# Gated transformer stack on eight cores: the cosine product of even items from SBUF, moved marks in VectorE's order, and residuals read from the shifted halves

## The chip, the cores and the metric

The kernel runs as one program on the 8 cores of one Trainium2 chip, in 32-bit floating point for almost all of its work. The metric is the device time of the slowest core in microseconds (us), the median of several executions. The engines of a core are called by the names that the profile uses: PE (TensorE), PEld (its weight loads), ACT (ScalarE), DVE (VectorE), POOL (GpSimd) and SP (the queue that issues most transfers).

## The reference

The input is x of 4 x 512 tokens of width 128. After a layer norm, one branch is an ordinary attention of 16 heads of width 8 through a latent of 32. The other branch is a stack of six layers; each layer is

```
x = local_attention(shift_tokens(x)) + x      # 16 heads of 64, windows of 32, l2-normed and rotated q and k
x = W2( a * gelu(gate) ) + x,  (a, gate) = layernorm(shift_tokens(x)) @ W1
```

`shift_tokens` moves the upper 64 of the 128 features by one token. The rotation is q * cos + swap(q) * sin, with scaled tables. The output is x + attention * silu(stack).

## The kernel before, in words

Two cores share a batch entry; each computes 288 final tokens and, for the layers before, the windows of 32 tokens that these need. A layer is cut into two parts by windows: the even part runs from window `layer` to window 8, and shrinks from 8 windows to 3; the odd part always has 6 windows. A part is cut into two items (`g` = 0 and 1, half of the 16 heads each). So there are 12 parts and 24 items; even items are the first of a part. A `slot` i handles scores and softmax of item i, prepares item i + 1, finishes item i - 1, and does a share of the feed-forward work of a neighbouring part.

Each engine goes through its slots in an order that is written by hand: `ORDER`, four strings per engine, of which slot i takes number i % 4. Slots 1 and 3 (i % 4) prepare an even item, slots 0 and 2 an odd one. The marks that matter here:

- PE: `Qa Qb`, `Ka Kb` project q and k into the PSUM tiles bQ and bK. `Va Vb` project v into bQ, over q. `Na Nb` sum the squares for the norms. `S0 S1` are scores, `O..` outputs, `Ya Yb` the output projection, `C` and `A` centre and variance of the layer norm, `H`, `D` the feed-forward products.
- ACT: `q` copies bQ to qE in SBUF with a scale (L753) and counts q_ev; `sq` squares bQ (L761) and counts sq_ok; `k`, `sk` do the same for k. `E` are the exponentials, `L` the logarithm and exponential that give 1 / deviation (L798, L800), `G`, `g`, `X` the gelu with its two table loads.
- DVE: `cq` multiplies q by the cosine table into qr (L982, read from bQ); `ck` multiplies kE by its table into kr (L985, both inputs in SBUF). `hq`, `hk` swap halves of the sine products (L993). `n` are the steps of the norms (L1000, L1006, L918, L921, L924, L1012), `d` those of the layer norm (L1082 to L1091), `t` and `T` transposes (L1033, L1053), `w` weighs scores (L1023) and takes their minimum, `G` gates the feed-forward (L1108), `s` the softmax sums.
- POOL: `uq`, `uk` multiply qE and kE by the sine table (L1259), `jq`, `jk` add them to qr and kr (L1268), `W` forms the weights of the scores (L1278), `n0`, `n1` normalise outputs (L1287).

Every engine works strictly in its order. PE's `value` waits for q_ev, sq_ok and the cosine, since v overwrites q in bQ; POOL's `jk` waits for `ck` and `hk`, `W` for the last step of `n`, and DVE's `w0` for `W`. Behind w0 stands `z`, which writes xa, the input of the next part's q.

The residual stream is held three times: xT, and the shifted copies xf (feed-forward input) and xa (attention input). `add_y` and `add_z` each write the upper and the lower half of the shifted copy, and then all of xT. In four even parts (`FIXED`, layers 0 to 3) `hold_start` multiplies one column of the copy by a flag, so that this column differs from xT.

Of the kernel before, what the change touches and what calls it, by code (L numbers as in the profile page):

```python
# [16 lines left out]
W = 32  # L17
# [4 lines left out]
NPAR = 5 + 2 * HN  # L22
# [46 lines left out]
    DVE=("T1 w0 cq w1 y t0 t1 hq hk d d d d n n ck s s T0+ G0+ n n n n",  # L69
# [3 lines left out]
    POOL=("n0 n1 uq uk jq jk n0+ W",  # L73
          "uq uk jq n1 jk W n0+",
          "n1 uq uk jq jk W n0+",
# [11 lines left out]
def gated_stack_kernel(nc, x, wq0, wl0, wk0, wv0, vec0, wog0, qkv, wo, par, w1, w2,  # L87
# [5 lines left out]
    with ctx:  # L93
# [94 lines left out]
        def sems(name, n=2):  # L188
            return [sem(f"{name}{k}") for k in range(n)]
# [22 lines left out]
            sem(n) for n in ("c_mm", "c_sq", "var_mm", "var_ln", "var_ex", "vr", "xn_ok", "hb_mm", "hb_ok"))  # L212
        ss_ln, ss_ex, mean_ok = (sem(n) for n in ("ss_ln", "ss_ex", "mean_ok"))
        h_mm, g_ok, h_ok, z_mm, z_add = sems("h_mm", HN), sems("g_ok", HN), sems("h_ok", HN), sem("z_mm"), sem("z_add")
        f_g, f_p, f_tr, f_o, st = (sem(n) for n in ("f_g", "f_p", "f_tr", "f_o", "st"))

        block = ctx.enter_context(nc.Block())
# [26 lines left out]
        def place(i):  # L244
            part, g = i // 2, i % 2
            return part, g, i % 2, *windows(part)

        def items_upto(part):
            return 2 * part + 2
# [125 lines left out]
        def _(pe):  # L375
# [50 lines left out]
            def value(i, half):  # L426
                part, g, _, ka, _, e = place(i)
                pe.wait_ge(q_ev, i + 1)
                pe.wait_ge(sq_ok[0], i + 1)
                pe.wait_ge(cos_ok[0], i + 1)  # L430
                for w in halves(ka, e, half):
                    for pp in range(2):
                        for hh in range(2):
                            r = 64 * pp + 32 * hh
                            o = mm(bQ[r:r + 32, 128 * (w - ka):128 * (w - ka) + 128].rearrange("p (k c) -> p k c", k=2),
                                   xa[:, W * w:W * w + W], slab[:, part // 2 % 2, GP * g + pp:GP * g + GP:2, 2, 64 * hh:64 * hh + 64])
                if half:
                    o.then_inc(v_mm, 1)
# [77 lines left out]
            def centre_x(part):  # L516
                _, qa, e = windows(part)
                keep_busy(part, 1)
                pe.wait_ge(xf_lo, part + 1)
                pe.wait_ge(xf_hi, part + 1)  # L520
                need(pe, z_add, part)
                mm(bF[1][:, 0:(e - qa) * W], centre, xf[:, W * qa:W * e]).then_inc(c_mm, 1)

            def variance(part):
                _, qa, e = windows(part)
                keep_busy(part, 1)
                pe.wait_ge(c_sq, part + 1)
# [188 lines left out]
        def _(act):  # L716
# [29 lines left out]
            def project(i, t):  # L746
                part, _, _, ka, _, e = place(i)
                n, src = (e - ka) * W, (bQ, bK)[t].rearrange("p (k t) -> p k t", k=GP)
                act.wait_ge((q_mm, k_mm)[t], i + 1)
                if t:  # L750
                    need(act, cos_ok[t], i)
                need(act, u_ok[t], i)
                act.activation((qE, kE)[t][:, :, 0:n], src[:, :, 0:n], ACT.Identity,  # L753
                               scale=scale(part // 2, t)).then_inc((q_ev, k_ev)[t], 1)
# [118 lines left out]
            for i in range(-1, ITEMS + 3):  # L873
                in_order(i, ORDER["ACT"], steps, begin, end)

            act.wait_ge(z_add, PARTS)
            act.activation(gate, xT[:, S - NQ:S], ACT.Silu).then_inc(f_g, 1)

        @block.vector
        def _(v):  # L880
# [105 lines left out]

            SWAP = [(i + 16) % 32 for i in range(32)]

# [66 lines left out]
            def hold_start(part, a, s, done):  # L1055
# [3 lines left out]
                col = a[64:128, W * START:W * START + 1]  # L1059
                v.tensor_scalar(col, col, flag_sb[64:128, 0:1], None, ALU.mult).then_inc(done, 1)  # L1060

            def add_y(part):
                _, qa, e = windows(part)
                n, c = (e - qa) * W, OFF + W * qa
                v.wait_ge(y_mm, part + 1)
                need(v, c_mm, part)
                fix = part in FIXED
                v.tensor_tensor(xf[64:128, W * qa + 1:W * e + 1], bF[0][64:128, 0:n], xT[64:128, c:c + n],
                                ALU.add).then_inc(yf if fix else xf_hi, 1)
                v.tensor_tensor(xf[0:64, W * qa:W * e], bF[0][0:64, 0:n], xT[0:64, c:c + n], ALU.add).then_inc(xf_lo, 1)  # L1070
                if fix:
                    hold_start(part, xf, yf, xf_hi)
                v.wait_ge(xf_hi, part + 1)
                v.wait_ge(xf_lo, part + 1)
                v.tensor_tensor(xT[:, c:c + n], bF[0][:, 0:n], xT[:, c:c + n], ALU.add).then_inc(y_add, 1)

            def deviations(part):
                _, qa, e = windows(part)
# [31 lines left out]

            def add_z(part):
                _, qa, e = windows(part)
                n, c, p = (e - qa) * W, OFF + W * qa, NPAR * (part // 2) + 4
                v.wait_ge(z_mm, part + 1)
                if part + 2 < PARTS:
                    fix = part in FIXED
                    if part % 2 == 0:

                        v.wait_ge(v_mm, items_upto(part + 1))
                    v.scalar_tensor_tensor(xa[64:128, W * qa + 1:W * e + 1], bF[1][64:128, 0:n], par_all[64:128, p:p + 1],  # L1120
                                           xT[64:128, c:c + n], ALU.add, ALU.add).then_inc(zf if fix else xa_hi, 1)
                    v.scalar_tensor_tensor(xa[0:64, W * qa:W * e], bF[1][0:64, 0:n], par_all[0:64, p:p + 1],
                                           xT[0:64, c:c + n], ALU.add, ALU.add).then_inc(xa_lo, 1)
                    if fix:
                        hold_start(part, xa, zf, xa_hi)
                    v.wait_ge(xa_hi, part + 3)
                    v.wait_ge(xa_lo, part + 3)
                v.scalar_tensor_tensor(xT[:, c:c + n], bF[1][:, 0:n], par_all[:, p:p + 1], xT[:, c:c + n],
                                       ALU.add, ALU.add).then_inc(z_add, 1)


            chains = {}
# [272 lines left out]
```

## Time and profile before

| | us |
|---|---|
| median of 3 executions | 488.18 (488.02 to 488.2) |
| the profiled execution | 488.58 |
| its span on the slowest core (core 5) | 486.8 |
| spans of the eight cores | 480.4 to 486.8 |
| busy: PE / DVE / ACT / POOL | 415.1 / 352.3 / 272.0 / 254.0 |

The span runs from the first to the last instruction of the slowest core; 1.8 us of the execution's time lie around it. Busy times are of core 5, whose trace is also used for all rows below unless they say otherwise.

### The profile page before, as it was taken

The numbers are of one execution on the slowest core, as the hardware profiler recorded it, in microseconds if no ns is written. First come the engines' busy times: TensorE is split into PE (matmuls) and PEld (weight loads), VectorE is DVE, ScalarE is ACT, GpSimd is POOL, SyncE is SP. The second block draws the span as 40 slices with busy tenths as digits, with TensorE's granted clock in tenths as the row PEclk, the third lists the DMA queues.
The fourth block names the chain that finished last, engine by engine and source line by source line (L and its number), as shares of the span: only waits on it lengthen the run. The fifth ranks groups of instructions, "written<-read, shape, count | busy, mean of one in ns | idle before, by whom it ended". The sixth has DMA issues, their size and how long they took to land.

```text
span 486.8 us, 20948 instructions; the slowest of 8 cores (480.4 to 486.8 us)
## 1 busy us (share of the span) xinstructions
PE 415.1 (85%) x8903; PEld 319.2 (66%) x8903; DVE 352.3 (72%) x870; ACT 272.0 (56%) x824; POOL 254.0 (52%) x183
## 2 busy tenths in 40 slices
PE   2786897887998989998989979889798897889885
PEld 1464322666876868877777768777677776777663
DVE  5549764485896994896878968779776787767843
ACT  3130357636557656657566675566745566475533
POOL 6353001455855854855738657377562766447520
PEclk9978589997999997999999999999999999999999
DMA  6763000011111111111111121111211112000000
GB/s 143 213 122 109 2 1 3 18 36 30 42 42 52 35 36 34 36 40 54 51 35 36 36 75 51 36 35 36 73 53 34 36 36 76 17 3 3 3 4 12
DMA packets 20268, 21.74 MB, mean 45 GB/s; under 512 B 2033, under 2 KB 18720, under 8 KB 20128
## 3 DMA queue, kind: packets, MB, share of 16 engines
q1 hardware_dynamic: 19960, 19.74, 14.6%
q8 instruction: 71, 1.16, 1.0%
q10 hardware_dynamic: 216, 0.66, 0.7%
q14 instruction: 21, 0.17, 0.1%
HBM read 18.67 MB, written 0.52 MB: 39 GB/s over the span
## 4 chain that ended last, share of the span: by engine, by line
PE 38%; DVE 26%; issue 14%; ACT 11%; POOL 7%; DMA 1%; ACTq 1%; SPq 0%; DVEq 0%; POOLq 0%
PE PS L377 38%; ACT temps L776 7%; POOL weights L1278 4%; DVE temps L993 3%; DVE qr L982 2%; POOL kr L1268 2%; DVE mx L1211 2%; ACT temps L761 2%; DVE root_t L918 2%; DVE temps L1033 2%; DVE temps L1023 2%; DVE kr L985 1%; DVE low L1026 1%; POOL qr L1268 1%; DVE ss_t L1000 1%
## 5 line engine op out<-in xcount | busy, mean ns | idle before, releaser
L1259 POOL TENSOR_TENSOR temps<-temps,rot_sb 128x768 f32<-128x768 f32 (+5 forms) x48 | 83.3, 1754 | 65.3 <-ACT temps L753 65.3
L776 ACT ACTIVATE temps<-temps,low 128x64 f32<-128x64 f32 x256 | 85.8, 340 | 39.9 <-DVE low L1026 39.8
L377 PE MATMUL PS<-xa,slab 128*128 128x192 f32 (+5 forms) x384 | 75.3, 348 | 6.2 <-DVE xa L1060 3.1
L377 PE MATMUL PS<-V,temps 32*32 32x64 f32 x4064 | 70.9, 216 | 5.8 <-DVE temps L1033 3.6
L377 PEld LDWEIGHTS PS<-V,temps 32*32 32x32 f32 x4064 | 60.0, 105 | 20.9 <-issue 11.5
L753 ACT ACTIVATE temps<-PS,par_all 128x768 f32<-128x768 f32 (+5 forms) x48 | 42.0, 874 | 56.4 <-PE PS L377 53.7
L377 PEld LDWEIGHTS PS<-xa,slab 128*128 128x128 f32 x384 | 64.5, 202 | 12.0 <-issue 8.6
L1268 POOL TENSOR_TENSOR kr<-kr,temps 128x768 f32<-128x768 f32 (+5 forms) x24 | 41.8, 1743 | 43.1 <-DVE kr L985 35.9
L1268 POOL TENSOR_TENSOR qr<-qr,temps 128x768 f32<-128x768 f32 (+5 forms) x24 | 42.9, 1788 | 26.9 <-DVE temps L993 26.8
L377 PE MATMUL PS<-slab,xa 128*32 128x128 f32 x1104 | 36.8, 283 | 16.7 <-DVE qr L982 16.7
L776 ACT ACTIVATION_READ_ACCUMULATOR temps<-temps,low 128x1 f32 x256 | 49.0, 191 | 0.0
L1278 POOL TENSOR_TENSOR weights<-rk_row,rn 128x768 f32<-128x768 f32 (+4 forms) x24 | 31.9, 1331 | 30.6 <-DVE rk_row L1012 30.6
L993 DVE STREAM_SHUFFLE temps<-temps 128x768 f32<-128x768 f32 (+5 forms) x48 | 46.9, 1001 | 0.0
L1287 POOL TENSOR_TENSOR oT<-oT,rd_row 128x384 f32<-128x384 f32 (+4 forms) x48 | 43.1, 908 | 5.8 <-DVE rd_row L1045 5.5
L982 DVE SCALAR_TENSOR_TENSOR qr<-PS,par_all,rot_sb 128x768 f32<-128x768 f32 (+5 forms) x24 | 23.5, 980 | 29.8 <-ACT temps L761 29.8
L377 PEld LDWEIGHTS PS<-slab,xa 128*32 128x32 f32 x1104 | 30.5, 113 | 20.8 <-issue 20.5
L377 PE MATMUL PS<-kr,qr 64*32 64x64 f32 (+1 forms) x2048 | 40.2, 225 | 0.7 <-POOL kr L1268 0.7
L377 PE MATMUL PS<-temps,const_sb 128*64 128x192 f32 (+5 forms) x384 | 38.8, 336 | 0.0
L761 ACT ACTIVATE temps<-PS 128x768 f32<-128x768 f32 (+5 forms) x48 | 37.4, 779 | 1.8 <-issue 1.8
L377 PEld LDWEIGHTS PS<-kr,qr 64*32 64x32 f32 x2048 | 32.3, 111 | 8.6 <-issue 6.8
L1023 DVE TENSOR_TENSOR temps<-PS,weights 128x384 f32<-128x384 f32 (+4 forms) x48 | 24.4, 509 | 18.3 <-POOL weights L1278 10.5
L377 PE MATMUL PS<-xc,w_sb 128*128 128x192 f32 (+9 forms) x144 | 29.6, 329 | 9.3 <-DVE xc L1091 7.0
(124 smaller groups left out, 701.3 us busy)
## 6 DMA issues: line engine op xcount, KB each, us to landing
slab<-qkv SPq DMA_DIRECT2D x40, 192.0 KB, 2.4
wo_sb<-wo SPq DMA_DIRECT2D x10, 256.0 KB, 2.9
w_sb<-w SPq DMA_DIRECT2D x6, 341.0 KB
slab<-qkv SPq DMA_DIRECT2D x1, 1536.0 KB, 11.6
rot_sb<-rot SPq DMA_DIRECT2D x1, 896.0 KB, 13.3
w_sb<-w SPq DMA_DIRECT2D x6, 128.0 KB
kst<-kst SPq DMA_DIRECT2D x2, 288.0 KB
wo_sb<-wo SPq DMA_DIRECT2D x1, 512.0 KB, 4.1
```

Of the source, the lines that this page charges most:

```text
L377: return pe.matmul(o, l, r, start=start, stop=stop, **k)
L753: act.activation((qE, kE)[t][:, :, 0:n], src[:, :, 0:n], ACT.Identity, scale=scale(part // 2, t)).then_inc((q_ev, k_ev)[t], 1)
L761: act.activation((sqq, sqk)[t][:, :, 0:n], src[:, :, 0:n], ACT.Square).then_inc(sq_ok[t], 1)
L776: n = act.activation(seg, seg, ACT.Exp, bias=low[:, par, p, w:w + 1], scale=-1.0, accum_out=psums[:, par, p, w:w + 1])
L918: v.tensor_tensor(t, a, r, ALU.mult).then_inc(s, 1)
L982: v.scalar_tensor_tensor(qr[par][:, :, 0:n], bQ.rearrange("p (k t) -> p k t", k=GP)[:, :, 0:n], scale, turn_by, ALU.mult, ALU.mult).then_i ...
L993: v.stream_shuffle(a, a, SWAP).then_inc(sh_ok[t], 1)
L1023: v.tensor_tensor(mine, bank(4 + p)[:, 0:64 * nq].rearrange("p (w c) -> p w c", c=64), weights[:, p, 0:nq, :], ALU.mult).then_inc(x_ok, 1)
L1259: pool.tensor_tensor((uq, uk)[t][:, :, 0:n], (qE, kE)[t][:, :, 0:n], rot_sb[:, 2 * t + 1:2 * t + 2, W * ka:W * e].broadcast_to([128, GP, n ...
L1268: pool.tensor_tensor(r, r, (uq, uk)[t][:, :, 0:n], ALU.add).then_inc(r_ok[t], 1)
L1278: pool.tensor_tensor(weights[:, :, 0:nq, :], rows, rn[:, par, 0:2, qa - ka:e - ka].unsqueeze(3).broadcast_to([128, 2, nq, 2 * W]), ALU.mul ...
L1287: pool.tensor_tensor(a, a, rd_row[:, par, p, 0:nq].rearrange("p w c -> p (w c)").unsqueeze(1).broadcast_to([128, 2, W * nq]), ALU.mult).th ...
```

## The change

Three things are changed. The cosine product of q of even items reads qE in SBUF instead of bQ and waits for q_ev instead of sq_ok; `value` of an even item no longer waits for it, and ACT's `q` waits for the cosine of the item before. In DVE's order `hk` goes behind the `d` and the first two `n` in slots 0 and 2, and `T1` behind `G2` in slots 1 and 3. In the 8 parts that are not FIXED the sums read the residual from the other shifted copy (in part 1 `add_y` still reads xT), and the third sum, that of all of xT, falls away; in the last two parts `add_z` writes xT alone, now in two halves instead of one operation.

```
-    DVE=("T1 w0 cq w1 y t0 t1 hq hk d d d d n n ck s s T0+ G0+ n n n n",
-         "G1 T1 G2 w0 z w1 cq t0 u hq n n hk ck t1 T0+ n n n n s s",
-         "T1 w0 cq w1 y t0 t1 hq hk d d d d n n ck s s T0+ G0+ n n n n",
-         "G1 T1 G2 w0 z w1 cq t0 hq n n hk ck t1 T0+ n n n n s s"),
+    DVE=("T1 w0 cq w1 y t0 t1 hq d d d d n n hk ck s s T0+ G0+ n n n n",
+         "G1 G2 T1 w0 z w1 cq t0 u hq n n hk ck t1 T0+ n n n n s s",
+         "T1 w0 cq w1 y t0 t1 hq d d d d n n hk ck s s T0+ G0+ n n n n",
+         "G1 G2 T1 w0 z w1 cq t0 hq n n hk ck t1 T0+ n n n n s s"),
...
+        xt_ok = sem("xt_ok")
...
+        def fixed_upto(part):
+            return sum(p in FIXED for p in range(part + 1))
...  value (PE)
-                pe.wait_ge(cos_ok[0], i + 1)
+                if i % 2:
+                    pe.wait_ge(cos_ok[0], i + 1)
...  centre_x and variance (PE)
-                need(pe, z_add, part)
+                need(pe, z_add, fixed_upto(part - 1))
+                if part + 1 < PARTS:
+                    pe.wait_ge(xa_lo, part + 2)
+                    pe.wait_ge(xa_hi, part + 2)
+                else:
+                    pe.wait_ge(xt_ok, 2)
-                pe.wait_ge(y_add, part + 1)
+                need(pe, y_add, fixed_upto(part))
...  project (ACT)
-                if t:
-                    need(act, cos_ok[t], i)
+                need(act, cos_ok[t], i)
...  cosine (DVE)
-                v.wait_ge((sq_ok[0], k_ev)[t], i + 1)
+                v.wait_ge(k_ev if t else sq_ok[0] if i % 2 else q_ev, i + 1)
-                if t == 0:
+                if t == 0 and i % 2:
-                    v.tensor_tensor(kr[g][:, :, W * ka:W * e], kE[:, :, 0:n], turn_by, ALU.mult).then_inc(cos_ok[t], 1)
+                    dst = kr[g][:, :, W * ka:W * e] if t else qr[par][:, :, 0:n]
+                    v.tensor_tensor(dst, (qE, kE)[t][:, :, 0:n], turn_by, ALU.mult).then_inc(cos_ok[t], 1)
...  add_y (DVE)
+            def halves_of(part, a, c, n, q):
+                if a is None:
+                    return xT[64:128, c:c + n], xT[0:64, c:c + n]
+                return a[64:128, q + 1:q + n + 1], a[0:64, q:q + n]
+                hi, lo_ = halves_of(part, None if fix or part < 2 else xa, c, n, q)
+                v.tensor_tensor(xf[64:128, q + 1:q + n + 1], bF[0][64:128, 0:n], hi, ALU.add).then_inc(yf if fix else xf_hi, 1)
+                v.tensor_tensor(xf[0:64, q:q + n], bF[0][0:64, 0:n], lo_, ALU.add).then_inc(xf_lo, 1)
                 if fix:
                     hold_start(part, xf, yf, xf_hi)
+                    v.wait_ge(xf_hi, part + 1)
+                    v.wait_ge(xf_lo, part + 1)
+                    v.tensor_tensor(xT[:, c:c + n], bF[0][:, 0:n], xT[:, c:c + n], ALU.add).then_inc(y_add, 1)
...  add_z (DVE): the same with xf as the source, into xa, or in the last two parts into both halves of xT (xt_ok)
```

## Rows read from the trace of the kernel before

**Rows 1.** The page, busy time, share of the span and instructions of each engine.

```profile
PE 415.1 (85%) x8903; PEld 319.2 (66%) x8903; DVE 352.3 (72%) x870; ACT 272.0 (56%) x824; POOL 254.0 (52%) x183
```

**Rows 2.** The cores: span and mean granted TensorE clock.

```profile
core 2: 480.4 us, clock 0.975
...
core 5: 486.8 us, clock 0.961
```

**Rows 3.** The waits: engine, line, waited for; us in total, times, longest.

```profile
DVE qr L982 <- ACT temps L761: 29.8, 12, 5.5
```

**Rows 4.** Timeline of ACT, slot 7: start, length, instruction, [idle before, releaser].

```profile
221.11 0.90 ACT L753 ACTIVATE temps<-PS,par_all 128x768 f32<-128x768 f32 x1 [0.84 <-PE PS L377]
221.91 0.80 ACT L761 ACTIVATE temps<-PS 128x768 f32<-128x768 f32 x1
```

**Rows 5.** Timeline of POOL, the same stretch.

```profile
222.09 3.62 POOL L1259 TENSOR_TENSOR temps<-temps,rot_sb 128x768 f32<-128x768 f32 x2 [4.25 <-ACT temps L753]
225.65 1.83 POOL L1268 TENSOR_TENSOR qr<-qr,temps 128x768 f32<-128x768 f32 x1
229.38 1.81 POOL L1268 TENSOR_TENSOR kr<-kr,temps 128x768 f32<-128x768 f32 x1 [1.89 <-DVE kr L985]
```

**Rows 6.** Timeline of DVE, the same stretch.

```profile
222.75 1.02 DVE L982 SCALAR_TENSOR_TENSOR qr<-PS,par_all,rot_sb 128x768 f32<-128x768 f32 x1 [1.85 <-ACT temps L761]
...
227.45 1.00 DVE L993 STREAM_SHUFFLE temps<-temps 128x768 f32<-128x768 f32 x1
228.35 0.94 DVE L985 TENSOR_TENSOR kr<-temps,rot_sb 128x768 f32<-128x768 f32 x1
...
230.17 1.05 DVE L918 TENSOR_TENSOR root_t<-root_a,rn 128x24 f32<-128x24 f32 x1
```

**Rows 7.** Timeline of PE, the same stretch: the value products of item 8.

```profile
223.91 1.52 PE L377 MATMUL PS<-slab,xa 128*32 128x128 f32 x48 [1.53 <-DVE qr L982]
```

**Rows 8.** Timeline of POOL, slot 9, between the joins of q and of k.

```profile
260.18 0.87 POOL L1287 TENSOR_TENSOR oT<-oT,rd_row 128x320 f32<-128x320 f32 x1
262.13 1.81 POOL L1268 TENSOR_TENSOR kr<-kr,temps 128x768 f32<-128x768 f32 x1 [1.09 <-DVE kr L985]
```

**Rows 9.** Timeline of DVE, slot 9: the cosine product of k.

```profile
261.12 0.94 DVE L985 TENSOR_TENSOR kr<-temps,rot_sb 128x768 f32<-128x768 f32 x1
```

**Rows 10.** Timeline of DVE, item 0: the cosine product of k.

```profile
27.92 1.94 DVE L985 TENSOR_TENSOR kr<-temps,rot_sb 128x1024 f32<-128x1024 f32 x1
```

**Rows 11.** Timeline of POOL: the joins of q of items 0 and 1.

```profile
28.73 3.35 POOL L1268 TENSOR_TENSOR qr<-qr,temps 128x1024 f32<-128x1024 f32 x1
...
102.09 2.35 POOL L1268 TENSOR_TENSOR qr<-qr,temps 128x1024 f32<-128x1024 f32 x1 [3.37 <-DVE temps L993]
```

**Rows 12.** Timeline of ACT, slot 6: the end of 1 / deviation.

```profile
209.17 0.36 ACT L800 ACTIVATE rstd<-rstd 128x192 f32<-128x192 f32 x1
```

**Rows 13.** Timeline of DVE, slot 6 and the start of slot 7.

```profile
208.60 1.06 DVE L993 STREAM_SHUFFLE temps<-temps 128x768 f32<-128x768 f32 x1
209.57 0.37 DVE L1082 SCALAR_TENSOR_TENSOR PS<-PS,rstd 128x192 f32<-128x192 f32 x1
...
211.34 0.95 DVE L985 TENSOR_TENSOR kr<-temps,rot_sb 128x768 f32<-128x768 f32 x1
...
216.99 0.56 DVE L1023 TENSOR_TENSOR temps<-PS,weights 128x384 f32<-128x384 f32 x1 [0.57 <-POOL weights L1278]
```

**Rows 14.** Timeline of POOL, slot 6: the weights.

```profile
215.41 1.47 POOL L1278 TENSOR_TENSOR weights<-rk_row,rn 128x768 f32<-128x768 f32 x1 [1.23 <-DVE rk_row L1012]
```

**Rows 15.** Timeline of DVE, slot 16: the first gating operation.

```profile
369.41 0.42 DVE L1108 SCALAR_TENSOR_TENSOR hid<-PS,hbias,hid 128x192 f32<-128x192 f32 x1 [0.83 <-ACT hid L826]
```

**Rows 16.** Groups by line on DVE: count, busy us, mean ns, idle before.

```profile
L1075 DVE TENSOR_TENSOR xT<-PS,xT 128x192 f32<-128x192 f32 (+4 forms) x12 | 4.0, 336 | 1.0
```

**Rows 17.** Timeline of DVE: the last residual sum, near the end.

```profile
481.67 0.42 DVE L1128 SCALAR_TENSOR_TENSOR xT<-PS,par_all,xT 128x192 f32<-128x192 f32 x1 [1.40 <-PE PS L377]
```

**Rows 18.** Timeline of PE, item 0: the value products.

```profile
26.90 3.64 PE L377 MATMUL PS<-slab,xa 128*32 128x128 f32 x64 [2.13 <-DVE qr L982]
```

More of the change, by code:

```diff
@@ L874, in _ @@
                 in_order(i, ORDER["ACT"], steps, begin, end)
-            act.wait_ge(z_add, PARTS)
+            act.wait_ge(xt_ok, 4)
             act.activation(gate, xT[:, S - NQ:S], ACT.Silu).then_inc(f_g, 1)
@@ L1060, in hold_start @@
                 v.tensor_scalar(col, col, flag_sb[64:128, 0:1], None, ALU.mult).then_inc(done, 1)
+            def halves_of(part, a, c, n, q):
+                if a is None:
+                    return xT[64:128, c:c + n], xT[0:64, c:c + n]
+                return a[64:128, q + 1:q + n + 1], a[0:64, q:q + n]
             def add_y(part):
                 _, qa, e = windows(part)
-                n, c = (e - qa) * W, OFF + W * qa
+                n, c, q = (e - qa) * W, OFF + W * qa, W * qa
                 v.wait_ge(y_mm, part + 1)
@@ L1067, in add_y @@
                 fix = part in FIXED
-                v.tensor_tensor(xf[64:128, W * qa + 1:W * e + 1], bF[0][64:128, 0:n], xT[64:128, c:c + n],
-                                ALU.add).then_inc(yf if fix else xf_hi, 1)
-                v.tensor_tensor(xf[0:64, W * qa:W * e], bF[0][0:64, 0:n], xT[0:64, c:c + n], ALU.add).then_inc(xf_lo, 1)
+                hi, lo_ = halves_of(part, None if fix or part < 2 else xa, c, n, q)
+                v.tensor_tensor(xf[64:128, q + 1:q + n + 1], bF[0][64:128, 0:n], hi, ALU.add).then_inc(yf if fix else xf_hi, 1)
+                v.tensor_tensor(xf[0:64, q:q + n], bF[0][0:64, 0:n], lo_, ALU.add).then_inc(xf_lo, 1)
                 if fix:
                     hold_start(part, xf, yf, xf_hi)
-                v.wait_ge(xf_hi, part + 1)
-                v.wait_ge(xf_lo, part + 1)
-                v.tensor_tensor(xT[:, c:c + n], bF[0][:, 0:n], xT[:, c:c + n], ALU.add).then_inc(y_add, 1)
+                    v.wait_ge(xf_hi, part + 1)
+                    v.wait_ge(xf_lo, part + 1)
+                    v.tensor_tensor(xT[:, c:c + n], bF[0][:, 0:n], xT[:, c:c + n], ALU.add).then_inc(y_add, 1)
             def deviations(part):
@@ L1112, in add_z @@
                 _, qa, e = windows(part)
-                n, c, p = (e - qa) * W, OFF + W * qa, NPAR * (part // 2) + 4
+                n, c, q, p = (e - qa) * W, OFF + W * qa, W * qa, NPAR * (part // 2) + 4
                 v.wait_ge(z_mm, part + 1)
[L1115 to L1125, printed above, removed]
+                fix = part in FIXED
@@ new lines, in add_z @@
+                if not fix:
+                    v.wait_ge(xf_hi, part + 1)
+                    v.wait_ge(xf_lo, part + 1)
+                hi, lo_ = halves_of(part, None if fix else xf, c, n, q)
+                last = part + 2 >= PARTS
+                if not last and part % 2 == 0:
+                    v.wait_ge(v_mm, items_upto(part + 1))
+                to_hi, to_lo = halves_of(part, None if last else xa, c, n, q)
+                v.scalar_tensor_tensor(to_hi, bF[1][64:128, 0:n], par_all[64:128, p:p + 1], hi,
+                                       ALU.add, ALU.add).then_inc(zf if fix else xt_ok if last else xa_hi, 1)
@@ L1126, in add_z @@
+                v.scalar_tensor_tensor(to_lo, bF[1][0:64, 0:n], par_all[0:64, p:p + 1], lo_,
+                                       ALU.add, ALU.add).then_inc(xt_ok if last else xa_lo, 1)
+                if fix:
+                    hold_start(part, xa, zf, xa_hi)
                     v.wait_ge(xa_hi, part + 3)
                     v.wait_ge(xa_lo, part + 3)
-                v.scalar_tensor_tensor(xT[:, c:c + n], bF[1][:, 0:n], par_all[:, p:p + 1], xT[:, c:c + n],
-                                       ALU.add, ALU.add).then_inc(z_add, 1)
+                    v.scalar_tensor_tensor(xT[:, c:c + n], bF[1][:, 0:n], par_all[:, p:p + 1], xT[:, c:c + n],
+                                           ALU.add, ALU.add).then_inc(z_add, 1)
```

## The prediction

> **What bounds the kernel now.** I read the page first. No engine fills the span; PE comes nearest with 85% [rows 1]. So the time is a chain that changes engines, and the next view was the chain of waits, to find where PE stands still: at the start of each part, where q has to be projected, scaled, squared and multiplied by the cosine before PE may overwrite bQ with v. The waits show it: in twelve places DVE idles 29.8 us in all for ACT's squares before the cosine of q [rows 3], one for each even item. The timelines of the four engines in one such place (slot 7, item 8) give the order in time: the copy to qE ends at 221.11 + 0.90 = 222.01, the squares at 222.71 [rows 4], the cosine runs from 222.75 for 1.02 [rows 6], and PE's value products start at 223.91 after 1.53 of idle [rows 7]. The reader should see what follows too: POOL starts its sine products at 222.09 and works without a break to 227.48 [rows 5], and idles 1.89 until DVE's cosine of k has ended at 229.29 [rows 5, 6]. That end releases the join of k, and with it scores and, through DVE's order, PE's outputs. The two cores in the view of cores differ by 6.4 us and in clock, 0.961 to 0.975 [rows 2]; the time is that of the slow one.
>
> **The cosine of even items, what it removes.** PE no longer waits for the cosine. Value products could start at the squares' end plus the 0.14 to 0.15 that lie between a release and PE's start (223.77 to 223.91 [rows 6, 7]): 222.71 + 0.14 = 222.85 instead of 223.91, 1.06 earlier, in twelve places.
>
> **What it adds.** The product now has two inputs in SBUF, like the cosine of k (0.94 for the same 768 columns [rows 6]), and starts at q_ev, when POOL's sine starts too. Two rows say what such a pair does to each other. A step of 24 columns (L918) took 1.05 us while POOL ran the join of k, and ended at 231.22, right behind POOL's 231.19 [rows 5, 6]. In item 0 the cosine of k took 1.94 and ended at 29.86 [rows 10]; POOL's join, begun at 28.73 under it, took 3.35 instead of the 2.35 of the same shape elsewhere [rows 11]. So DVE was held by POOL and POOL by DVE: POOL overlapped 29.86 - 28.73 = 1.13 and lost 1.00, all but 0.13.
>
> The Trainium skill, page "SBUF — State Buffer", section "Who interferes with whom", states this as a rule: a VectorE instruction with two SBUF inputs contends with a GpSimd instruction that reads SBUF, and whichever issues second is fully blocked until the first has finished. The trace agrees, by the 1.05 and the 3.35 [rows 6, 11]. Taken without the 0.13, the rule would make each hold below 0.89 instead of 0.76 and the sum about 1.4 us larger.
>
> Who comes first: DVE starts 0.04 behind ACT's end (222.71 to 222.75), POOL 0.08 (222.01 to 222.09) [rows 4, 5, 6]. So the new cosine runs from 222.05 to 222.99, and POOL's first sine loses 222.99 - 222.09 - 0.13 = 0.77. If POOL came first, the cosine would slip in behind the first sine and hold the second as long; the sum is the same.
>
> **Into an even part (slots 3, 7, ..., 5 places).** POOL's sines end at 225.71 + 0.77 = 226.48 and the join of q at 227.48 + 0.77 = 228.25. DVE reaches the swap of k earlier, since the norms are 1.06 earlier, but the swap needs the second sine: 226.5 to 227.5. The cosine of k comes then, 0.9 earlier than before, and meets the join of q on POOL. It is held to 228.25 and ends about 0.81 later (768 of 1024 columns, which took 29.86 - 28.78 = 1.08 after the release in item 0 [rows 10]; the sine ahead of the join that starts at 28.73 ends about 0.05 behind that start, as 225.71 stands behind 225.65 [rows 5, 11]): 229.06 against 229.29, 0.23 earlier. So of 1.06 about 0.8 is lost. Narrower parts (3 to 5 windows) shorten POOL's work more than the rest; I take -0.3 each, -1.5 for five; ends 0 and -1.06.
>
> **Into an odd part (slots 1, 5, ..., 6 places).** There POOL's order has a normalisation (0.87) between the joins. Today it fits into the wait for the cosine of k, 260.18 to 261.05, and the join of k starts at 262.13 after 1.09 of idle [rows 8]. With everything 0.77 later on POOL, the normalisation would start at 260.95, but the held cosine of k comes first, and ends at 260.95 + 0.81 = 261.76 instead of 262.06 [rows 9]; the normalisation ends at about 262.6, and the join starts there, 0.45 later than today. In late layers the normalisation is half as long; I take +0.2 each, +1.2 for six; ends -1.06 and +0.5.
>
> **Item 0.** Here PE waited 2.13 for the cosine [rows 18], and POOL's joins are far from being needed. The gain is the cosine's length, an estimate from 1.02 for 768 columns: 1.02 x 1024 / 768 = 1.36, -1.4. Ends 0 and -2.1.
>
> **The swap of k behind the layer norm (12 places, slots 0 and 2).** In slot 6 the swap starts at 208.60, the layer norm's first step at 209.57, and ACT's 1 / deviation ends at 209.53 [rows 12, 13]. So the swap fills a wait. Moved, it leaves DVE idle until 209.53, and then stands between the norms and the cosine of k at 211.34: 0.97 later there. Queued behind it are the softmax sums, a transpose, the gating and the steps that end in rk_row; POOL's weights wait 1.23 for rk_row [rows 14], DVE's w0 waits 0.57 for the weights [rows 13], and z, xa and the next q follow w0. So up to 0.9 here. The other end is slot 16: DVE idles 0.83 for the gelu before its first gating [rows 15], which hides the delay. I take half, 0.45 in 12 places, +5.4; ends 0 and +11. T1 behind G2 lets the down product start up to 0.37 earlier, but z stands behind w0, which waits for the weights; nothing, with -0.3 each (6 x -0.3 = -1.8) as the other end.
>
> **Residuals.** The xT sums fall away in 8 of 12 places in add_y (0.336 each [rows 16]) and in 6 in add_z. Behind add_y DVE next waits for exponentials or for 1 / deviation (as at 209.53), behind add_z for q_ev (1.85 of idle at 222.75 [rows 6]); these waits cover the operations. I take nothing; if every one counted, about -5. At the end the last sum becomes two operations of 0.42 [rows 17] in a row on the path to silu: +0.4. New waits on xa and xf are met long before.
>
> **Sum.** -1.5 + 1.2 - 1.4 + 5.4 + 0.4 = +4.1. On the profiled execution's 488.58 that is 492.7; the median of the runs is 0.4 lower, so 492.3.
>
> **Rivals.**
> - The cosine's gain is kept: POOL is not held by the new cosine, because it starts reading before DVE does or because the one long row of item 0 [rows 11] had another cause. Then the join of q ends at 227.48 as today, the cosine of k soon after at 228.3, and eleven parts start about 1.05 earlier: -11.6 - 1.4 + 0.4 + 5.4 = -7.2, 481.0. It decides for "faster" once more than about a third of the 1.06 passes. For it: POOL's idle 1.89 and 1.09 [rows 5, 8]. Against: the two held rows.
> - The swap's delay is hidden everywhere, as in slot 16 [rows 15]: +4.1 - 5.4 = -1.3, 486.9. Against: 0.57 and 1.23 of waiting in slot 6.
> - Both together: -12.6, 475.6.
> - The slow cores' clock changes: 6.4 us separate core 5 from core 2 [rows 2]. A shifted pattern of idle PE could lose or add such a stretch, say 5 us: 487 or 497.
>
> **Chances.** The forecast 0.50 (488.5 to 495); gain kept 0.18; swap hidden 0.14; both 0.04; clock better 0.07, worse 0.07. A measurement here can tell about 0.2% (1 us) from no change. Faster: 0.18 + 0.04 + most of the hidden swap and of the better clock, 0.11 = 0.33. Same: their rest and the lower edge of the forecast, 0.12. Slower: 0.55. The range runs from the kept gain to the upper bound of the forecast: 481 to 496; only the joint rival and the worse clock lie outside.
>
> **What would show it.** Right: in slots 1 and 3 the new cosine starts within 0.05 of q_ev and the first sine lasts about 2.6 instead of 1.8; the cosine of k lasts about 1.6 to 1.8 and ends with POOL's join plus 0.8; value products start 1.06 earlier. In slot 6 the layer norm's first step shows a wait for ACT and the cosine of k starts 0.9 later against it. Wrong: sines that keep 1.8, a join of k that starts 1 us earlier after q_ev, or a w0 that no longer waits for the weights.

## The result: 1.25% slower

The changed kernel takes 492.43 and 495.86 us, against 488.1 us for the kernel before beside it: a ratio of 1.0125, 95% interval [1.0064, 1.0185]. Two further runs (501.88 and 505.25 us, which bring the median of four to 498.87) had two cores of one die at a granted clock of 0.90 to 0.91 and are left out of the ratio. The forecast was 492.3 us, slower.

The slowest core is now core 6. The page and the view of cores answer to [rows 1, 2]:

```profile
PE 414.2 (84%) x8903; PEld 319.1 (65%) x8903; DVE 364.1 (74%) x858; ACT 271.4 (55%) x824; POOL 266.3 (54%) x183
```

```profile
core 2: 487.7 us, clock 0.972
...
core 6: 490.7 us, clock 0.958
```

PE has the same work. DVE is busy 11.8 us longer although it has 12 instructions fewer, and POOL 12.3 us longer with the same 183: time in which they held each other. Core 2 had 480.4 us at a clock of 0.975 and has 487.7 at 0.972, so the loss is for the most part not the clock's.

Where PE waits is in the view of groups by line: first two groups of before, then the same two of after (count | busy, mean ns | idle before, releasers).

```profile
L377 PE MATMUL PS<-V,temps 32*32 32x64 f32 x4064 | 70.9, 216 | 5.8 <-DVE temps L1033 3.6 <-issue 2.0
...
L377 PE MATMUL PS<-slab,xa 128*32 128x128 f32 x1104 | 36.8, 283 | 16.7 <-DVE qr L982 16.7
```

```profile
L382 PE MATMUL PS<-V,temps 32*32 32x64 f32 x4064 | 71.1, 216 | 14.6 <-DVE temps L1044 11.8 <-issue 2.6
...
L382 PE MATMUL PS<-slab,xa 128*32 128x128 f32 x1104 | 35.8, 278 | 3.4 <-ACT temps L771 1.9 <-DVE qr L992 1.5
```

The wait of the value products (slab,xa) fell by 13.3 us, as the change meant. The wait of the output products (V,temps) for DVE's transposed softmax rose by 8.2. Slot 7 shows how one became the other. Here are DVE, POOL and PE of core 6 in that slot (start, length, instruction, [idle before, releaser]); the copy to qE ends at 219.76.

```profile
219.79 0.96 DVE L996 TENSOR_TENSOR qr<-temps,rot_sb 128x768 f32<-128x768 f32 x1 [1.26 <-ACT temps L763]
...
224.07 0.19 DVE L1017 TENSOR_SCALAR root_a<-ss_t 128x24 f32<-128x24 f32 x1
...
225.18 1.63 DVE L996 TENSOR_TENSOR kr<-temps,rot_sb 128x768 f32<-128x768 f32 x1
```

```profile
219.84 4.39 POOL L1281 TENSOR_TENSOR temps<-temps,rot_sb 128x768 f32<-128x768 f32 x2 [4.25 <-ACT temps L763]
224.17 1.83 POOL L1290 TENSOR_TENSOR qr<-qr,temps 128x768 f32<-128x768 f32 x1
226.90 1.81 POOL L1290 TENSOR_TENSOR kr<-kr,temps 128x768 f32<-128x768 f32 x1 [0.90 <-DVE kr L996]
```

```profile
220.60 1.52 PE L382 MATMUL PS<-slab,xa 128*32 128x128 f32 x48 [0.48 <-ACT temps L771]
...
227.36 0.87 PE L382 MATMUL PS<-V,temps 32*32 32x64 f32 x48 [0.77 <-DVE temps L1044]
```

The cosine starts 0.03 behind q_ev, 0.05 ahead of POOL. The two sines take 4.39 instead of 3.62 [rows 5], 0.77 more. The cosine of k is held to the end of the join of q (226.00) plus 0.81. The join of k starts 7.14 behind q_ev; before it was 229.38 - 222.01 = 7.37 [rows 4, 5]. PE starts the value products 1.06 earlier and then stands 0.77 before its outputs.

The moved swap is seen in slot 6, on core 6: ACT's 1 / deviation, DVE, and POOL's weights.

```profile
206.01 0.36 ACT L810 ACTIVATE rstd<-rstd 128x192 f32<-128x192 f32 x1
```

```profile
206.41 0.37 DVE L1099 SCALAR_TENSOR_TENSOR PS<-PS,rstd 128x192 f32<-128x192 f32 x1 [0.87 <-ACT rstd L810]
...
208.18 1.00 DVE L1004 STREAM_SHUFFLE temps<-temps 128x768 f32<-128x768 f32 x1
209.09 0.94 DVE L996 TENSOR_TENSOR kr<-temps,rot_sb 128x768 f32<-128x768 f32 x1
...
214.73 0.56 DVE L1034 TENSOR_TENSOR temps<-PS,weights 128x384 f32<-128x384 f32 x1 [0.55 <-POOL weights L1300]
```

```profile
213.15 1.47 POOL L1300 TENSOR_TENSOR weights<-rk_row,rn 128x768 f32<-128x768 f32 x1 [1.23 <-DVE rk_row L1023]
```

DVE now idles 0.87 for the deviation. From its end (206.37) the cosine of k starts 2.72 later instead of 1.81, the weights 6.78 instead of 5.88 and w0 8.36 instead of 7.46 [rows 12 to 14]: 0.90 passes whole to the weights and to w0.

### The profile page after: what moved, and what is told of

It is laid out like the page before. It is cut to its first block, busy times and chain, and to the rows that moved or that the text cites. A ratio compares the mean times of both kernels' runs of the same rounds, so it can differ in the third digit from the quotient of the medians.

```text
span 490.7 us, 20942 instructions; the slowest of 8 cores (486.1 to 490.7 us)
## 1 busy us (share of the span) xinstructions
PE 414.2 (84%) x8903; PEld 319.1 (65%) x8903; DVE 364.1 (74%) x858; ACT 271.4 (55%) x824; POOL 266.3 (54%) x183
## 4 chain that ended last, share of the span: by engine, by line
PE 43%; DVE 29%; issue 12%; ACT 7%; POOL 5%; DMA 4%; SPq 0%; DVEq 0%; POOLq 0%; ACTq 0%
PE PS L382 42%; DVE kr L996 4%; ACT temps L786 3%; POOL weights L1300 3%; DVE temps L1004 3%; DVE root_t L928 2%; POOL kr L1290 2%; DVE mx L1233 2%; DVE ss_t L1011 2%; DMA kst<-oT 1%; DVE temps L1044 1%; DVE temps L1034 1%; DVE rk_row L1023 1%; DVE hid L1125 1%; DVE oT L1064 1%
## 5 line engine op out<-in xcount | busy, mean ns | idle before, releaser
L1281 POOL TENSOR_TENSOR temps<-temps,rot_sb 128x768 f32<-128x768 f32 (+5 forms) x48 | 92.3, 1942 | 60.9 <-ACT temps L763 60.8
L382 PE MATMUL PS<-xa,slab 128*128 128x192 f32 (+5 forms) x384 | 76.8, 353 | 9.2 <-DVE xa L1071 5.0
L382 PE MATMUL PS<-V,temps 32*32 32x64 f32 x4064 | 71.1, 216 | 14.6 <-DVE temps L1044 11.8
L382 PEld LDWEIGHTS PS<-xa,slab 128*128 128x128 f32 x384 | 65.6, 207 | 14.5 <-issue 7.0
L1309 POOL TENSOR_TENSOR oT<-oT,rd_row 128x384 f32<-128x384 f32 (+4 forms) x48 | 46.7, 983 | 6.6 <-DVE rd_row L1056 5.4
L382 PE MATMUL PS<-xc,w_sb 128*128 128x192 f32 (+9 forms) x144 | 29.6, 329 | 12.3 <-DVE hid L1125 7.8
L382 PE MATMUL PS<-slab,xa 128*32 128x128 f32 x1104 | 35.8, 278 | 3.4 <-ACT temps L771 1.9
L382 PEld LDWEIGHTS PS<-slab,xa 128*32 128x32 f32 x1104 | 29.4, 111 | 7.4 <-issue 4.6
L876 ACT ACTIVATE temps<-PS 128x576 f32<-128x576 f32 x32 | 20.0, 652 | 24.4 <-PE PS L382 24.1
```

What stands on the lines that cost most here:

```text
L382: return pe.matmul(o, l, r, start=start, stop=stop, **k)
L876: act.activation(PT[lot % 2][:, c], unit_banks(n)[:, :, 0:NQ], ACT.Exp).then_inc(a_exp, 1)
L1281: pool.tensor_tensor((uq, uk)[t][:, :, 0:n], (qE, kE)[t][:, :, 0:n], rot_sb[:, 2 * t + 1:2 * t + 2, W * ka:W * e].broadcast_to([128, GP, n ...
L1309: pool.tensor_tensor(a, a, rd_row[:, par, p, 0:nq].rearrange("p w c -> p (w c)").unsqueeze(1).broadcast_to([128, 2, W * nq]), ALU.mult).th ...
```

## The experiments

Three measures stand beside the ratio, because cores differ in clock from run to run.

**Equal clock:** all cores of all runs with a clock of 0.94 or more, spans fitted by one line for all kernels (-2.54 us for each 0.01 of clock) and an own constant for each kernel; the difference of the constants, with a 95% interval from drawing the runs anew.

**Same chip:** the same difference, but only against the executions of the kernel before that ran beside it on the same chip (e1 to e4, e5 to e8 and e9 to e12 ran on three chips). At equal clock the kernel before itself takes 483.4, 484.4 and 484.1 us on these chips (at a clock of 0.965). This difference of 1.0 us is not in the intervals of the first column, so where the two columns differ, the second counts. For the changed kernel it rests on one execution of the kernel before. The median clock is that of all cores of all executions.

**Steps:** the time between the starts of POOL's weights of successive items, in the profile, as the mean of the three shortest of eight cores, less that of before; 12 steps to odd items (slots 0 and 2, where the swap was moved; the first of them holds layer 0's attention and varies by 1 us), 6 into an odd part, 5 into an even part. The column of item 0 is the start of its weights; in the six kernels that leave item 0 alone it runs from -0.9 to +0.6, so differences of that size mean nothing there. The last column is the time from the last weights to the end.

| kernel | ratio, 95% | equal clock, us | same chip, us | median clock | item 0 | odd | into odd | into even | behind the last |
|---|---|---|---|---|---|---|---|---|---|
| changed | 1.0125 [1.0064, 1.0185] | +6.5 [5.8, 7.4] | +6.2 [5.5, 7.1] | 0.965 | -2.1 | +6.8 | +0.8 | +0.3 | +1.3 |
| e1 swap | 1.0334 [1.0263, 1.0405] | +7.3 [6.8, 7.9] | +7.9 [7.3, 8.4] | 0.948 | -0.1 | +7.3 | +0.2 | +0.7 | 0.0 |
| e2 cosine | 0.9958 [0.9918, 0.9998] | -0.8 [-1.2, -0.6] | -0.3 [-0.7, 0.0] | 0.971 | -1.7 | 0.0 | +1.8 | +0.4 | 0.0 |
| e3 residual | 1.0011 [0.9982, 1.0039] | -0.1 [-0.5, +0.2] | +0.4 [0.0, 0.8] | 0.966 | -0.9 | +0.2 | 0.0 | 0.0 | +1.2 |
| e4 changed, old swap | 1.0015 [0.9983, 1.0047] | -1.0 [-1.7, -0.5] | -0.5 [-1.0, +0.1] | 0.964 | -2.1 | +0.2 | +0.8 | +0.2 | +1.3 |
| e5 one input | 0.9945 [0.9909, 0.9981] | -1.7 [-2.1, -1.1] | -2.2 [-2.8, -1.5] | 0.967 | -1.8 | +1.1 | -0.1 | -0.9 | 0.0 |
| e6 first item | 0.9942 [0.9911, 0.9974] | -0.8 [-1.3, -0.3] | -1.3 [-1.9, -0.7] | 0.968 | -1.8 | +0.9 | 0.0 | 0.0 | +0.1 |
| e7 T1 behind G2 | 1.0210 [1.0153, 1.0268] | -0.2 [-0.9, +0.3] | -0.7 [-1.4, -0.2] | 0.956 | +0.6 | +1.2 | -0.9 | 0.0 | +0.2 |
| e8 one step | 1.0142 [1.0098, 1.0186] | +6.1 [5.5, 6.6] | +5.6 [5.0, 6.1] | 0.967 | -0.4 | +6.4 | 0.0 | 0.0 | 0.0 |
| e9 swap ahead | 0.9933 [0.9913, 0.9953] | -2.2 [-2.6, -1.8] | -2.3 [-2.8, -1.9] | 0.968 | -0.2 | +3.7 | -1.6 | -3.7 | +0.1 |
| e10 ahead and first | 0.9879 [0.9855, 0.9903] | -2.8 [-3.3, -2.3] | -3.0 [-3.5, -2.4] | 0.970 | -1.9 | +3.8 | -1.6 | -3.8 | +0.1 |
| e11 shifted code | 0.9995 [0.9966, 1.0024] | +0.1 [-0.4, +0.4] | -0.1 [-0.5, +0.4] | 0.966 | +0.6 | -0.8 | 0.0 | -0.1 | +1.3 |
| e12 ahead and cosine | 0.9957 [0.9923, 0.9991] | -0.6 [-1.0, -0.3] | -0.8 [-1.2, -0.4] | 0.968 | -2.1 | +0.1 | +2.8 | -1.3 | 0.0 |

**e1, the moved swap alone** (slots 0 and 2, on the kernel before).

```
- T1 w0 cq w1 y t0 t1 hq hk d d d d n n ck s s T0+ G0+ n n n n
+ T1 w0 cq w1 y t0 t1 hq d d d d n n hk ck s s T0+ G0+ n n n n
```

> The kernel before with one edit: in VectorE's order of slots 0 and 2 the swap of k stands behind the layer norm's four steps and two norm steps. Theory (the swap used to fill a wait and now stands on the path to POOL's weights): the twelve slots that hold it grow by about 0.5 us each, as the traces of before and after show (odd items' weights fall back by +6.2 us in twelve steps), so about +6, 494 us. Rival 1 (the delay is covered as in slot 16, and the growth of those slots in the changed kernel comes from the held cosine products or from the transposed order of T1 and G2): 0, 488 us.

Measured: odd steps +7.3, equal clock +7.3. The theory holds and rival 1 falls; the swap alone is more than the whole loss. The ratio says more still, +16 us, because the cores of this kernel run at a median of 0.948. On core 2 PE falls to half the clock in slot 9 (PE's timeline, then columns window, length, PE busy, granted clock):

```profile
245.30 0.85 PE L377 MATMUL PS<-xc,w_sb 128*85 128x192 f32 x4 [0.58 <-DVE hid L1108]
...
248.53 2.26 PE L377 MATMUL PS<-hid,w_sb 128*128 128x192 f32 x6 [1.45 <-DVE hid L1108]
...
253.48 5.31 PE L377 MATMUL PS<-xa,slab 128*128 128x192 f32 x16
```

```profile
240.00:250.00 10.00, 7.65 (x220) 0.91 0.09 23
250.00:260.00 10.00, 10.00 (x100) 0.57 0.07 21
```

There the projections last 5.31; on core 2 of the kernel before they last 2.85, behind idle times of 0 and 1.05 where these are 0.58 and 1.45. Why the changed kernel, with the same delay, kept 0.965 was not settled.

**e2, the cosine alone** (the hunks of the change in the cosine, in ACT's copy and in PE's value products, with the old orders and residuals).

```
+ v.wait_ge(k_ev if t else sq_ok[0] if i % 2 else q_ev, i + 1)
+ if t == 0 and i % 2:
```

> The kernel before with the cosine change alone: for even items the product reads qE and the table, both in SBUF, starts when the copy to qE ends, and PE's value products of those items no longer wait for it. Theory (VectorE and POOL hold each other, so that only item 0 gains): -2.0 at item 0, +1.3 over the eleven later parts as the two traces show it, so about -0.7, 487.5 us, with even items' cosine of k at 1.6 us instead of 0.95. Rival 1 (the gain of 1.06 per part is there, and the moved swap ate it in the changed kernel): eleven parts at -1.05 and item 0, about -13, 475 us. Rival 2 (the holds cost more without the swap's delay, since POOL is then nearer to the path): +3, 491 us.

Measured: -0.8 at equal clock, -0.3 on the same chip. The theory holds; neither -13 nor +3 is there. Taken with the odd slot that follows, the five steps into even parts sum to -0.2 and the six into odd parts to +1.1.

**e3, the residuals alone** (add_y, add_z and their waits as changed, all else as before).

> The kernel before with the residual change alone: sums are read from the shifted halves xa and xf, the sums into xT stand only where a window is held back, and the last sum comes as two half-height operations. Theory (the removed sums lie under waits): +0.4 from the last sum in two, 488.6 us; if PE's last outputs also fall to the lower clock as in the changed kernel's tail, +1.8, 490 us. Rival (the removed sums stood on the path): 14 sums at 0.34, about -5, 483 us.

Measured: -0.1 at equal clock, +0.4 on the same chip; the steps between the first and the last weights are unchanged, so the removed sums lay under waits. Behind the last weights it is +1.2, as in the changed kernel, but not by the clock, as the expectation had it: PE waits ahead of its very last output product, and the view of waits names nothing that ends the wait. Why the whole grows by less than these 1.2 was not settled. The changed kernel, core 6:

```profile
470.04 1.54 PE L382 MATMUL PS<-V,temps 32*32 32x64 f32 x95 [0.45 <-DVE temps L1044]
472.31 0.24 PE L382 MATMUL PS<-V,temps 32*32 32x64 f32 x1 [0.73 <-issue]
```

**e4, the changed kernel with the swap of k in its old place** (in slots 0 and 2 "hq hk d d d d n n ck").

> The changed kernel with the swap of k back in its old place in slots 0 and 2; everything else as changed. Theory (the swap is the loss): about 6 us less than the changed kernel, within 1.5 us of the kernel before, 487 to 489.5 us. Rival 1 (the loss lies in the cosine or the residuals): still above 492 us. Rival 2 (the swap's delay hides a gain of the cosine): below 483 us.

Measured: ratio 1.0015, -1.0 at equal clock, -0.5 on the same chip: the theory. Putting back one instruction of the order removes about 7 us (+6.5 to -1.0, or +6.2 to -0.5), and the odd steps go from +6.8 to +0.2.

**e5, the cosine alone with one input in SBUF** (on e2; even items only).

```
+ elif t == 0:
+     v.stream_shuffle(qr[par][:, :, 0:n], qE[:, :, 0:n], SAME).then_inc(cos_ok[t], 1)
```

> The kernel with the cosine change alone, but for even items the operation on VectorE has one input in SBUF: a shuffle that leaves every element in its place, from qE to qr, with the same waits. The multiplication of q by the cosine table is left out for even items. Theory (POOL and VectorE hold each other because the new product reads two inputs from SBUF): POOL's first sine of even items keeps 1.8 us instead of 2.6, and each of eleven parts starts about 0.7 to 1.0 us earlier than in the kernel before, -8 to -11 with item 0, 477 to 480 us at the same clock. Rival (the earlier value products are worth nothing whatever POOL does, because the join of k depends on something else): as the cosine change alone, 487 to 488 us.

Measured: -1.7 at equal clock, of which item 0 alone gives 0.8 (e6); on the same chip -2.2, of which item 0 gives 1.3. The sines keep their 3.62, so POOL is not held, and yet steps into odd parts and into wide even parts gain nothing (-0.02 to +0.02 for items 2, 6, 4 and 8, each with the slot behind it); only the narrow even parts gain (-0.2, -0.6 and -0.8 for items 12, 16 and 20 with the slot behind each). The theory's condition came true and its gain did not. Slot 7 on core 4, DVE, POOL, PE; q_ev is at 215.20:

```profile
215.24 1.02 DVE L988 STREAM_SHUFFLE qr<-temps 128x768 f32<-128x768 f32 x1
...
219.51 1.18 DVE L1011 TENSOR_SCALAR root_a<-ss_t 128x24 f32<-128x24 f32 x1
...
220.63 1.02 DVE L998 STREAM_SHUFFLE temps<-temps 128x768 f32<-128x768 f32 x1
221.53 0.95 DVE L991 TENSOR_TENSOR kr<-temps,rot_sb 128x768 f32<-128x768 f32 x1
```

```profile
215.28 3.62 POOL L1264 TENSOR_TENSOR temps<-temps,rot_sb 128x768 f32<-128x768 f32 x2 [4.25 <-ACT temps L753]
218.86 1.80 POOL L1273 TENSOR_TENSOR qr<-qr,temps 128x768 f32<-128x768 f32 x1
```

```profile
216.05 1.52 PE L377 MATMUL PS<-slab,xa 128*32 128x128 f32 x48 [0.48 <-ACT temps L761]
...
223.03 0.87 PE L377 MATMUL PS<-V,temps 32*32 32x64 f32 x48 [1.00 <-DVE temps L1038]
```

The kernel before, the norm's second step in the same slot, on DVE:

```profile
227.34 0.18 DVE L1006 TENSOR_SCALAR root_a<-ss_t 128x24 f32<-128x24 f32 x1
```

The norm's second step (24 columns) starts 4.31 behind q_ev, as in the changed kernel; before it was 227.34 - 222.01 = 5.33. In the changed kernel the join of q, late by the hold, starts 4.41 behind q_ev, and the step is through with 0.19. Here the join starts at 3.66, so that the step meets it and lasts 1.18: it ends at 220.69, right behind the join's 220.66. Taking one hold away has brought another. Behind it in DVE's queue stand the swap of k, the cosine of k and the transposition t1, for which PE waits 1.00. The Trainium skill, page "SBUF — State Buffer", section "Who interferes with whom", lists tensor_scalar among the operations that can take both of VectorE's ports and so contend with GpSimd although they read a single tensor; the 1.18 agrees.

**e6, item 0 alone** (the product from SBUF only for i == 0).

> The kernel before with the cosine read from qE for item 0 only. Theory (item 0's value products no longer wait and nothing else changes): POOL's weights of item 0 start 2 us earlier in the profile, and the whole run gains what of that reaches the first softmax product, 1 to 2 us, 486 to 487 us. Rival (layer 0's attention ends when something else ends, so that the earlier item 0 is absorbed): 0, 488.3 us.

Measured: -0.8 at equal clock, -1.3 on the same chip, ratio 0.9942. The weights of item 0 start 1.8 earlier, and part of that reaches the end. The first figure lies between theory (1 to 2 us) and rival, the second within the theory.

**e7, T1 behind G2 alone** (slots 1 and 3: "G1 G2 T1" for "G1 T1 G2").

> The kernel before with one edit: in VectorE's order of slots 1 and 3 the transposition T1 stands behind the gating G2. The prediction put this at nothing, with -1.8 us as the other end. The two traces say -0.3 for the step into each odd part but the first two (the step of the changed kernel without the swap against that of the cosine alone), about -1.0 in all: 487.4 us. Rival (that difference belongs to the residuals): 0, 488.3 us.

Measured: -0.2 [-0.9, +0.3] at equal clock, -0.7 [-1.4, -0.2] on the same chip. The steps into odd parts do gain 0.9, and the odd steps behind layer 0 give 0.7 of it back in the profile. So between the expected -1.0 and nothing the runs do not decide. The ratio of 1.0210 says nothing of the order: in two of the three executions behind it two cores of a die ran at a clock of 0.91 to 0.92, and over all executions 21 of 56 cores were below 0.94. What lowers the clock was not settled.

**e8, the swap behind the first step of the layer norm** (slots 0 and 2: "hq d hk d d d n n ck").

> The kernel before with the swap of k behind the first of the layer norm's four steps in slots 0 and 2, the other three steps and the norms behind it. Theory (the wait for 1 / deviation, ahead of the first step, is the only one that hides the swap, so any place behind that step puts it on the path to POOL's weights): the twelve odd items' steps grow by 7 us in all as with the whole move, 495 us at the same clock. Rival (the place between the norms and the cosine of k is what costs): less than 2 us, 488 to 490 us.

Measured: +6.1 at equal clock, +5.6 on the same chip, odd steps +6.4. The theory: it is not the place next to the cosine of k that costs, but leaving the wait for 1 / deviation. At a clock of 0.967 the ratio is 1.0142, under half of e1's loss: but for 1 to 2 us the rest of e1 is clock.

**e9, the swap of k ahead of the norms in slots 1 and 3** (on the kernel before).

```
- ... cq t0 hq n n hk ck t1 ...
+ ... cq t0 hq hk n n ck t1 ...
```

> The kernel before with one edit: in VectorE's order of slots 1 and 3 the swap of k stands ahead of the two norm steps instead of behind them. The run with one input showed the norm's second step (24 columns) held until POOL's join of q ended, and the swap and the cosine of k queued behind it. Theory (what sets a part's start is that queue: join of q, then swap, then cosine, one after another): the swap now runs under the join, the cosine of k starts about 0.85 us earlier in each of eleven parts, -0.7 each on the mean, about -8, 480 us. Rival (the join of k or PE's outputs wait for something else as well, as with every gain so far): 0 to -2, 486 to 488 us.

Measured: ratio 0.9933, -2.2 at equal clock: faster, but a quarter of what the theory said. The weights do start earlier, -3.7 in sum into even parts and -1.6 into odd parts. The odd slots behind the even parts give 3.5 back; the 1.6 stays. Slot 7 on core 2, DVE, then PE; q_ev is at 215.89:

```profile
219.61 1.05 DVE L993 STREAM_SHUFFLE temps<-temps 128x768 f32<-128x768 f32 x1
...
221.31 0.95 DVE L985 TENSOR_TENSOR kr<-temps,rot_sb 128x768 f32<-128x768 f32 x1
```

```profile
217.78 1.52 PE L377 MATMUL PS<-slab,xa 128*32 128x128 f32 x48 [1.53 <-DVE qr L982]
...
223.65 0.86 PE L377 MATMUL PS<-V,temps 32*32 32x64 f32 x46
224.70 0.27 PE L377 MATMUL PS<-V,temps 32*32 32x64 f32 x2 [0.18 <-issue]
...
227.43 0.76 PE L377 MATMUL PS<-kr,qr 64*32 64x64 f32 x40
```

The scores of the kernel before in the same slot:

```profile
233.20 0.76 PE L377 MATMUL PS<-kr,qr 64*32 64x64 f32 x40
```

The cosine of k starts 5.42 behind q_ev instead of 228.35 - 222.01 = 6.34 [rows 4, 6]. But PE, once its value products have begun, has no wait for DVE up to the scores: it is itself the bound there, and starts them no earlier (11.54 behind q_ev, before 233.20 - 222.01 = 11.19).

**e10, e9 with item 0's product from SBUF.**

> The swap of k ahead of the norm steps in slots 1 and 3, and the cosine read from qE for item 0 only. Theory (the two gains add): about 1 us below the swap ahead alone, 479 us. Rival (item 0's gain is absorbed in layer 0's attention): the same as the swap ahead alone.

Measured: 483.93 us, ratio 0.9879 [0.9855, 0.9903], -2.8 at equal clock, 0.6 [0.1, 1.2] below e9: the two gains add, as the theory has it, though not to its 479 us. It is faster than both kernels; a clock of 0.970 helps it too.

**e11, 64 waits that are met at once ahead of PE's stream** (on e3).

> The residual change alone, with 64 waits that are met at once ahead of PE's first transposition, where PE idles; nothing else. In the residual change alone PE's last output product of the last part comes 0.5 to 0.85 us behind the one before it, with no wait that the profile shows. Theory (the place of the instruction in PE's stream makes the pause, not the work): the pause is gone from there and the stretch behind the last weights grows by 0.4 us instead of 1.2 to 1.3. Rival (the pause belongs to the order of work around it): still 1.2 to 1.3. The whole time stays within 1 us of the kernel before either way.

Measured: still +1.3 behind the last weights, so the stretch is as the rival said. The pause, though, has moved by 16 products (core 2):

```profile
459.46 1.31 PE L382 MATMUL PS<-V,temps 32*32 32x64 f32 x79 [0.45 <-DVE temps L1045]
461.35 0.43 PE L382 MATMUL PS<-V,temps 32*32 32x64 f32 x17 [0.58 <-issue]
```

So the pause goes with the place in PE's instruction stream. The trace records the 64 waits as 31 more entries of PE, and counted from the start the entry behind the pause has the same number, 18107, on every core of e3 and e11 and on the seven cores of the changed kernel that show it. In the kernel before this number falls on products of the output projection, of 0.16 us each, and nothing pauses there. 64 waits were too few to push the pause out of the outputs.

The view of DMA queues names what the view of waits does not. Core 0 of e3, from 455 to 465 us (queue, packets, MB, share):

```profile
q8 instruction: 1, 0.02, 0.6%
```

On all these cores such a packet, of 16 KB, ends 1.3 to 1.6 us before entry 18107 starts. A pause of the same kind stands in the kernel before, ahead of entry 15547 on each core (0.4 to 1.2 us), and there too a packet ends 1.3 to 1.5 us before. In e11 four cores pause at 15547, with the packet 1.3 to 1.4 us before, and four do not, with 1.6 to 2.6. So PE seems to wait for its code at these places; no run was made to test that.

**e12, e9 with the cosine of all even items from SBUF.**

> The swap of k ahead of the norm steps in slots 1 and 3, and the cosine change for all even items. Theory (the first sine is still held by the cosine and the join of q ends 0.77 us later, which the earlier value products cannot make good): most of the gain of the swap ahead is lost, the parts start within 0.3 us of the kernel before, 486 to 488 us. Rival (once the swap is out of the way the earlier value products count): at or below the swap ahead alone, 480 us or less.

Measured: -0.6 at equal clock against -2.2 for e9, ratio 0.9957. The theory: with the product in SBUF most of e9's gain is gone. Into odd parts the steps grew by 2.8 in sum, 0.47 each, more than the 0.3 expected.

## Why the prediction came out, and the step that did not

| term | forecast | measured |
|---|---|---|
| into even parts (5) | -1.5 | -0.2 (e2) |
| into odd parts (6) | +1.2 | +1.1 (e2) |
| item 0 | -1.4 | -2.1 at its weights; -0.8, same chip -1.3, in the whole (e6) |
| swap of k | +5.4 | +7.3 (e1), +6.7 to +7.5 (changed less e4) |
| T1 behind G2 | 0 | -0.2, same chip -0.7 (e7) |
| residuals | 0 | 0.0 between the weights (e3) |
| behind the last weights | +0.4 | +1.2 to +1.3 |
| sum | +4.1 | +6.5 at equal clock |

The measured terms do not add up to the measured whole: with -0.8 for item 0 and +7.3 for the swap they give about +8.4. One to two us of this stay open, among them what the tail is worth in the whole.

**The swap.** Right in mechanism: DVE's first layer norm step shows the wait for ACT, the cosine of k comes 0.9 later, and so do weights and w0. The size was too small: half of 0.9 was taken, 7.3 / 12 = 0.61 was paid. Slot 16, named as the place where the delay hides, is such a place in the changed kernel (+0.1 for item 17 against e4), but in e1 it paid 0.45. The rival that the delay is hidden everywhere falls.

**The holds.** Slot 7 came out as worked: the first sine by 0.77, the cosine of k at the join's end plus 0.81, the join of k 0.23 earlier. In slot 9 the join of k came 0.38 later against q_ev, worked out as 0.45, and in the order foreseen there: the cosine of k, held by the join of q (257.19 + 1.82 = 259.01), ends 0.82 behind it, and the normalisation, begun under the cosine, 0.71 behind that.

```profile
257.19 1.82 POOL L1290 TENSOR_TENSOR qr<-qr,temps 128x768 f32<-128x768 f32 x1
258.96 1.58 POOL L1309 TENSOR_TENSOR oT<-oT,rd_row 128x320 f32<-128x320 f32 x1
260.51 1.80 POOL L1290 TENSOR_TENSOR kr<-kr,temps 128x768 f32<-128x768 f32 x1
```

```profile
258.18 1.65 DVE L996 TENSOR_TENSOR kr<-temps,rot_sb 128x768 f32<-128x768 f32 x1
```

(Core 6; the normalisation, 1.58, took 0.87 before [rows 8].)

**The step that failed** is the reason given for "so of 1.06 about 0.8 is lost", and with it the rival "the cosine's gain is kept". The loss itself came out in slot 7, where 0.23 was kept. But both take it that without the held sine the 1.06 would arrive. e5 took that hold away and nothing arrived in the wide parts. The norm's second step, moved forward, runs into the join of q, and the swap, the cosine of k and t1 queue behind it; "the cosine of k soon after at 228.3" left out that queue. So the first sine's hold is true and measured and sets the start in the changed kernel, but behind it stands a second bound of the same size. e9 shows the other side: with the queue shortened, PE is the bound, since its value products still wait for the cosine. PE's chain and DVE's queue end within 1 us of each other, and relieving one brings the other out. What both together would give, an early product that holds nobody and the swap ahead of the norms, was not tried. The -1.5 that rested on this step was mis-sized too: -0.2 came in the part for which it was worked out, and the three narrower ones, where more gain was expected, gave +0.5, -0.2 and 0.0 in e2.

**Item 0.** PE's wait of 2.13 [rows 18] went altogether, the upper end of the term rather than the cosine's length, but in e6 only 0.8 to 1.3 of it reaches the end.

**The tail.** The last sum in two operations did cost about 0.4 (0.42 and 0.41 in a row, the second 0.46 behind the first); the other 0.8 is PE's pause, which was in no part of the sum. The whole of e3 and e11 shows less of these 1.2 (+0.4 and -0.1 on the same chip).

**Clock.** The rival of 5 us did not decide here: the changed kernel's cores have a median of 0.965, those of before 0.967. The whole came near the forecast because the terms that were too high and too low partly cancel, which is luck, and the forecast's range held both runs.

## What to carry to other kernels

An instruction that fills a wait is free only at that place; moved behind the end of the wait, it costs its length on everything queued behind it, and what ended the idle time ahead of it in the profile shows which it is. Before a wait is priced as removable, follow the freed engine to its next wait and ask what, with everything a little earlier, meets whom: here two chains ended within 1 us of each other. Where cores differ in clock, compare spans at equal clock and step by step, or a change of order is mistaken for one of work.

## What the runs showed of the hardware

- A tensor_scalar of 24 columns on DVE, with one tensor as its input, lasted 1.18 us instead of 0.19 while POOL added two SBUF tensors, and ended 0.03 behind it (e5).
- Where POOL's first sine ran under DVE's product of two SBUF inputs, it lost the overlap less 0.10 to 0.15 us, whatever the size: overlaps of 0.51 to 1.21 us cost 0.37 to 1.10 (twelve even items on eight cores, the changed kernel and e2).
- PE paused 0.3 to 1.2 us ahead of entry 18107 of its instruction stream, and a 16 KB packet of the queue q8, named instruction, ended 1.3 to 1.6 us before it went on; 64 waits ahead, 31 entries of the trace, moved the pause by 16 products and left the number (changed kernel, e3, e11).
- After idle times of 0.58 and 1.45 us in close succession PE was granted the lower level, 1.2 GHz, for most of 250 to 260 us (0.57), and 16 projections took 5.31 instead of 2.85 us (e1).
